# A two-layer recurrent and attention network on one core: three roots issued earlier, near products taken whole, keys and shared expert by pairs of blocks, the last five blocks of a scatter in the next stage

## The edit

It has five parts. (1) In the first stage the square roots of quarters 1 to 3 stand four blocks earlier in ScalarE's order. (2) In the projection stage queries and values of a block come from two matmuls of 512 columns in place of four of 256. (3) In the second half of that stage keys, feature sums and shared expert go by pairs of blocks: hidden products have 256 columns in place of 128, one bank for each half of the hidden rows, and the features of a pair stand behind its clamps. (4) The scatter in the projection stage ends after block 26 of 0 to 31; rows of the other five are loaded and sent at the start of the attention stage, the first expert rows are loaded only when these have landed, and the schedule of the experts starts at 44 in place of 17. (5) ScalarE writes the wrap-around and a copy of the head's K (or V) behind it into one tile, from which each near product is taken in one piece.

```diff
+SENT_EARLY = 27
@@ stage_norm_gate0_and_constants, scalar
-                        if (c + 2) % QC == 0:
-                            deviation((c + 2) // QC)
+                        if c + 2 + AHEAD < NC and (c + 2 + AHEAD) % QC == 0:
+                            deviation((c + 2 + AHEAD) // QC)
@@ stage_projections_and_routing, gpsimd
-                for j in range(NJ):
+                for j in range(SENT_EARLY):
                     pool.wait_ge(row_in[j % RING], 16 * (j // RING) + 16)
                     for n in range(TOPK):
                         pool.indirect_dma_start(xs_dram, ...)
@@ tensor
-                    for i in range(2):
-                        for d in range(KD):
-                            last = pe.matmul(qvp[b][:, i * D:(i + 1) * D], XT[:, d, j, :],
-                                             WQKV[:, d, 2 * i * D:2 * i * D + D], ...)
+                    for d in range(KD):
+                        last = pe.matmul(qvp[b].rearrange("p (s n) -> p s n", s=2), XT[:, d, j, :],
+                                         WQKV[:, d, :].rearrange("p (s n) -> p s n", n=D)[:, 0:3:2, :], ...)
...
+                def hidden(u):
+                    for m in range(KD):
+                        if u:
+                            pe.wait_ge(gate_ready, KD * (u - 1) + m + 1)
+                        for s, w in enumerate((w1s, w3s)):
                             for d in range(KD):
-                                last = pe.matmul(hp[b][:, s, m, :], w[:, d, m * P:(m + 1) * P], XT[:, d, j, :], ...)
+                                last = pe.matmul(hp[m][:, s, :], w[:, d, m * P:(m + 1) * P], XT[:, d, 2 * u:2 * u + 2, :], ...)
+                        last.then_inc(h_ready, 1)
+                for u in range(NJ // 2):
+                    keys(2 * u)
+                    keys(2 * u + 1)
+                    if u >= 1:
+                        sums(2 * u - 2)
+                        sums(2 * u - 1)
+                    if u >= 2:
+                        shared(2 * u - 4)
+                        shared(2 * u - 3)
+                    hidden(u)
@@ scalar
+                for u in range(NJ // 2):
+                    for j in (2 * u, 2 * u + 1):
+                        act.copy(K[:, :, j, :], by_head(kgp[j % 2])).then_inc(k_taken, 1)
+                    for j in (2 * u, 2 * u + 1):
+                        act.activation(low[j % 2][:], low[j % 2][:], ACT.Exp).then_inc(ex_ready, 1)
+                    if u >= 2:
+                        store_two(2 * u - 4)
+                    for m in range(KD):
+                        act.activation(th[u % 2][:, m, :], hp[m][:, 0, :], ACT.Tanh, scale=0.5).then_inc(th_ready, 1)
@@ vector
+                for u in range(NJ // 2):
+                    smaller(2 * u)
+                    smaller(2 * u + 1)
+                    for j in (2 * u, 2 * u + 1):
+                        if u:
+                            gates(u - 1, j % 2)
...
+                            tap(n, o)
+                        features(j)
@@ stage_experts_and_attention
-    START, END = 17.0, elapsed(STEPS * NH - 1)
+    START, END = 44.0, elapsed(STEPS * NH - 1)
@@ sync
+                for n, j in enumerate(range(SENT_EARLY, NJ)):
+                    if n >= RING:
+                        sp.wait_ge(sent[n % RING], 16 * TOPK * (n // RING))
+                    sp.dma_start(xr[n % RING], token_rows(xn1_dram, j)).then_inc(row_in[n % RING], 16)
+                sp.wait_ge(scattered, 1)
                 load_tokens(0, 0, True)
@@ scalar
-                    act.copy(wrap[which][:], slot[n % NSLOT][:]).then_inc(wrapped, 1)
+                    act.copy(lead[which][:, 0:HALF, :], slot[n % NSLOT][:]).then_inc(wrapped, 1)
+                    act.copy(lead[which][:, HALF:HALF + NJ, :], (K, V)[which][:, h, :, :]).then_inc(led, 1)
@@ gpsimd
+                for n, j in enumerate(range(SENT_EARLY, NJ)):
+                    pool.wait_ge(row_in[n % RING], 16 * (n // RING) + 16)
+                    for i in range(TOPK):
+                        pool.indirect_dma_start(xs_dram, ...)
...
+                pool.sem_inc(scattered, 1)
@@ vector
-                            for js, ks in back(K, h, 0, o):
-                                link(ve.tensor_tensor(prod[:, js, :], q[:, js, :], ks, ALU.mult))
+                                ve.wait_ge(led, 2 * h + 1)
+                            link(ve.tensor_tensor(prod[:], q, back(K, h, 0, o), ALU.mult))
```

More of the change, by code:

```diff
@@ L132, in stage_norm_gate0_and_constants @@
     QC = NC // QUARTERS
+    AHEAD = 4
     with Core(nc) as k:
@@ L803, in _, with stage_mix0 @@
                 take(NG - 1)
-def stage_mix0(nc, X, w_qkv, w_gate, ws1, ws2, ws3, ident, XN, G0, Y, XT, WQKV, WG, WS, LG, x1_dram,
+def stage_mix0(nc, X, w_qkv, w_gate, ws1, ws2, ws3, ident, XN, G0, Y, XT, WQKV, WS, LG, x1_dram,
                xn1_dram):
@@ L822, in stage_mix0 @@
         w_in = k.sem("f_w_in")
+        WG = k.sb("f_wg", [P, D // P, NE])
         LT = k.sb("f_lt", [NE, NJ, P])
@@ L1012, in stage_projections_and_routing @@
         fk = [k.sb(f"g_fk{b}", [P, D]) for b in range(2)]
-        th = [k.sb(f"g_th{b}", [P, KD, P]) for b in range(2)]
+        th = [k.sb(f"g_th{b}", [P, KD, 2 * P]) for b in range(2)]
         zs = [k.sb(f"g_zs{b}", [P, D]) for b in range(2)]
@@ L1026, in stage_projections_and_routing @@
         ie, ig = k.sb("h_ie", [P, NE]), th[1][:].rearrange("p m t -> p (m t)")[:, 0:NTL]
-        tri, ones = th[0][:, 0, :], th[0][:, 1, :]
+        tri, ones = th[0][:, 0, 0:P], th[0][:, 1, 0:P]
         ng, sa, ends, ex = k.sb("h_ng", [P, NE]), k.sb("h_sa", [P, NE]), k.sb("h_ends", [P, NE]), low[0][:, 0:NTL]
@@ L1031, in stage_projections_and_routing @@
         lg = [bank[n][:].rearrange("p (j e) -> p j e", e=NE) for n in range(2)]
-        hp = [bank[n][:].rearrange("p (s m t) -> p s m t", s=2, m=KD) for n in range(2)]
+        hp = [bank[m][:].rearrange("p (s t) -> p s t", s=2) for m in range(KD)]
         qvp = [bank[2 + b][:] for b in range(2)]
@@ L1066, in _ @@
                     sp.dma_start(xr[j][:], token_rows(xn1_dram, j)).then_inc(row_in[j], 16)
-                for j in range(RING, NJ):
+                for j in range(RING, SENT_EARLY):
                     sp.wait_ge(sent[j % RING], 16 * TOPK * (j // RING))
@@ L1107, in _ @@
                 for b in range(RING):
-                    pool.wait_ge(sent[b], 16 * TOPK * NJ // RING)
+                    pool.wait_ge(sent[b], 16 * TOPK * len(range(b, SENT_EARLY, RING)))
             @block.tensor
@@ L1126, in _ @@
                         pe.wait_ge(v_taken, j - 1)
-                    for i in range(2):
-                        for d in range(KD):
-                            last = pe.matmul(qvp[b][:, i * D:(i + 1) * D], XT[:, d, j, :],
-                                             WQKV[:, d, 2 * i * D:2 * i * D + D],
-                                             start=(d == 0), stop=(d == KD - 1))
+                    for d in range(KD):
+                        last = pe.matmul(qvp[b].rearrange("p (s n) -> p s n", s=2), XT[:, d, j, :],
+                                         WQKV[:, d, :].rearrange("p (s n) -> p s n", n=D)[:, 0:3:2, :],
+                                         start=(d == 0), stop=(d == KD - 1))
                     last.then_inc(qv_ready, 1)
@@ L1158, in shared @@
                 def shared(j):
-                    b = j % 2
-                    pe.wait_ge(gate_ready, j + 1)
+                    u, t, b = j // 2, j % 2, j % 2
+                    pe.wait_ge(gate_ready, KD * u + KD)
                     if j >= 2:
@@ L1164, in shared, with keys @@
                     for m in range(KD):
-                        last = pe.matmul(zp[b], th[b][:, m, :], w2s[:, m, :], start=(m == 0), stop=(m == KD - 1))
+                        last = pe.matmul(zp[b], th[u % 2][:, m, t * P:(t + 1) * P], w2s[:, m, :],
+                                         start=(m == 0), stop=(m == KD - 1))
                     last.then_inc(z_ready, 1)
-                for j in range(NJ):
+                def keys(j):
                     b = j % 2
@@ L1176, in _ @@
                     last.then_inc(k_ready, 1)
[L1177 to L1180, removed]
+                def hidden(u):
[3 more added lines that the diff above has]
+                        for s, w in enumerate((w1s, w3s)):
                             for d in range(KD):
-                                last = pe.matmul(hp[b][:, s, m, :], w[:, d, m * P:(m + 1) * P], XT[:, d, j, :],
+                                last = pe.matmul(hp[m][:, s, :], w[:, d, m * P:(m + 1) * P], XT[:, d, 2 * u:2 * u + 2, :],
                                                  start=(d == 0), stop=(d == KD - 1))
[L1184 to L1188, removed]
+                        last.then_inc(h_ready, 1)
[9 more added lines that the diff above has]
+                    hidden(u)
+                sums(NJ - 2)
                 sums(NJ - 1)
-                shared(NJ - 2)
+                shared(NJ - 4)
```

(85 more changed lines are left out.)

## The computation

```python
xn = layernorm(x);  s = s4d(xn)                         # layer 0
g = silu(xn @ weight.T + pooled(xn) @ disha)
x = x + s * g
xn = layernorm(x)                                       # layer 1
q, k, v = heads(xn @ Wqkv)                              # 8 heads of 32
offsets = [0, 1, 2, 4, ..., 2048]                       # 13 distances back
sc = einsum('bhsd,bhskd->bhsk', q, k[pos - offsets]) / sqrt(32)
tele = einsum('bhsk,bhskd->bhsd', softmax(where(pos >= offsets, sc, -inf)), v[pos - offsets])
conv = depthwise_causal_conv(v, conv_w)                 # 7 taps
fq, fk = elu(q) + 1, elu(k) + 1
low = (fq @ (fk.T @ v)) / (fq @ fk.sum(tokens) + 1e-6)
s = xn + (tele + conv + low) @ Wo
weights, indices = top_k(softmax(xn @ Wg), 4)           # 32 experts, at most 2048 tokens each
y = sum_over_experts(weight * (silu(xg @ w1) * (xg @ w3)) @ w2)
z = (silu(xn @ Ws1) * (xn @ Ws3)) @ Ws2                 # shared expert
x = x + s * silu(y + z)
```

## Baseline

| what | before |
|---|---|
| median of 3 runs | 1454.02 us |
| time of the profiled execution | 1451.28 us |
| its span in the profile | 1449.5 us |
| granted TensorE clock, mean of the span | 0.873 of full speed |
| PE (TensorE matmul) busy | 1060.1 us, 73% |
| DVE (VectorE) busy | 1135.2 us, 78% |
| POOL (GpSimd) busy | 598.6 us, 41% |
| ACT (ScalarE) busy | 497.7 us, 34% |

### Its profile

One profiled execution on the slowest core, in us unless ns is written; L12 is line 12 of the kernel. 1 busy time (PEld: TensorE's weight loads), 2 busy tenths in 40 slices (PEclk: granted clock), 3 DMA queues, 4 the chain that ended last, 5 costly groups with the idle time before them and its releaser, 6 DMA issues. The chain is left out here.

```text
span 1449.5 us, 23390 instructions
## 1 busy us (share of the span) xinstructions
PE 1060.1 (73%) x7440; PEld 801.9 (55%) x7440; DVE 1135.2 (78%) x2046; ACT 497.7 (34%) x1009; POOL 598.6 (41%) x444
## 2 busy tenths in 40 slices
PE   5646564564505998988579898989988998577776
PEld 4435454343402787887356565656666665355554
DVE  6779996963587787888587888889897989477776
ACT  4357675310043463333223323232323332223332
POOL 0100000007900147777307162534436180877775
PEclk9868888556756999999789999999999999789898
DMA  8136562999334114555456576757675767277765
GB/s 279 60 132 222 194 216 101 293 313 336 106 102 159 31 51 146 172 175 175 156 160 191 181 227 186 218 181 218 201 230 169 239 187 217 73 217 214 215 207 156
DMA packets 244967, 264.72 MB, mean 183 GB/s; under 512 B 22016, under 2 KB 229248, under 8 KB 242816
## 3 DMA queue, kind: packets, MB, share of 16 engines
q1 hardware_dynamic: 195808, 191.27, 42.3%
q10 hardware_dynamic: 36768, 38.54, 7.9%
q0 software_dynamic: 12288, 33.57, 7.3%
HBM read 166.57 MB, written 96.73 MB: 182 GB/s over the span
## 5 line engine op out<-in xcount | busy, mean ns | idle before, releaser
L1677 POOL TENSOR_TENSOR j_acc<-j_acc,j_pr 128x1024 f32<-128x1024 f32 x80 | 191.2, 2390 | 14.2 <-DVEq L1748 2.9
L1104 POOL DMA_INDIRECT slots_in<-g_xr,SIDX x128 | 144.7, 1130 | 70.7 <-issue 68.9
L1568 PEld LDWEIGHTS j_hp<-j_xT,j_wa 128*128 128x128 f32 x1280 | 156.6, 194 | 9.3 <-issue 5.9
L1568 PE MATMUL j_hp<-j_xT,j_wa 128*128 128x128 f32 x1280 | 157.2, 276 | 0.5 <-issue 0.5
L1832 POOL DMA_INDIRECT m_gt<-slots_out,GIDX x128 | 138.6, 1083 | 39.7 <-issue 38.7
L1677 POOL TENSOR_TENSOR j_acc<-j_pr 128x1024 f32<-128x1024 f32 x8 | 18.8, 2350 | 307.7 <-DVEq L1748 307.7
L1593 PE MATMUL j_slot<-V,SH 128*128 128x512 f32 x224 | 117.0, 642 | 23.5 <-DVE j_pr L1740 21.9
L1717 DVE TENSOR_REDUCE j_sc<-j_prod 128x32 f32<-128x1024 f32 x104 | 127.7, 1228 | 3.6
L1593 PE MATMUL j_slot<-K,SH 128*128 128x512 f32 x224 | 110.7, 612 | 17.9 <-PEq L1060 12.0
L1641 ACT COPY j_ob<-j_op 128x512 f32<-128x512 f32 x80 | 46.9, 586 | 193.6 <-PE j_op L1580 193.6
L557 PE MATMUL c_vtp<-ident,c_v 128*128 128x128 f32 x256 | 45.9, 354 | 90.4 <-DVE c_v L484 90.4
(11 more groups left out here) (298 smaller groups left out, 2425.1 us busy)
## 6 DMA issues: line engine op xcount, KB each, us to landing
j_wa<-in_L_ffn_W_dram SPq DMA_DIRECT2D x320, 128.0 KB
slots_in<-zero SPq DMA_DIRECT2D x20, 1024.0 KB, 5.3
j_xs<-slots_in SPq DMA_DIRECT2D x80, 256.0 KB, 3.1
j_wb<-in_L_ffn_W_dram SPq DMA_DIRECT2D x160, 128.0 KB, 2.5
slots_out<-j_ob ACTq DMA_DIRECT2D x80, 256.0 KB, 2.9
v_powers<-c_v SPq DMA_DIRECT2D x16, 1024.0 KB, 4.0
e_table<-padded_taps SPq DMA_DIRECT2D x32, 512.0 KB, 7.2
e_table<-v_powers SPq DMA_DIRECT2D x32, 512.0 KB, 6.2
```

Source lines behind the costliest of these rows:

```text
L1104: pool.indirect_dma_start(xs_dram, bass.IndirectOffsetOnAxis(SIDX[:, j, n:n + 1], 0), xr[j % RING][:], None, bounds_check=SLOTS - 1, oob_i ...
L1568: last = pe.matmul(hp[b][:, i, own], WA[b][:, t, i, d, :], xT[b][:, d, own], start=(d == 0), stop=(d == KD - 1))
L1677: pool.tensor_tensor(dst, first[:], PR[n % NPR][:], ALU.add).then_inc(folded, 1)
```

## Expected

The prediction took GpSimd's scatter and VectorE's loop over blocks to bound the projection stage's second half. It summed 1454 - 22 (projection stage) - 2 (roots) - 5 (attention stage) = 1425 us, range 1411 to 1440 us.

## Measured

The kernel now needs 1.4% less time.

The kernel after the change takes 1433.04 us (median of 6 runs, 1425.35 to 1435.62) against 1452.61 us before (median of 6 runs by its side): 19.6 us less, a ratio of 0.9861 with a 95% interval of 0.983 to 0.9893. The forecast was 1425 us, 1411 to 1440 us.

The account below looks back on a forecast made before the run.

Parts of the forecast that it names:

- The projection stage, forecast 22 us: Projection stage: scatter's end near 676 us, VectorE's near 678 us, stage's near 681 us; 22 us gained.
- the scatter leave the end of the stage: Projection stage: 20 of 128 issues leave, 20 x 1.40 = 28 us, putting the scatter's end near 676 us.
- near 701 us: Projection stage before the change: at one scatter DMA every 1.40 us, the 128th starts near 701 us.
- a stage that ends at 681 us: Projection stage after the change: VectorE ends near 678 us and the stage near 681 us.
- by pairs I expect most of the other 18 us to go: VectorE's projection loop: of 29.0 us waiting for keys, 11.1 fall at the start; pairs remove most of the rest.
- own work stays the same: VectorE's projection loop: its own work is unchanged, so only its waits can shrink.
- Some 5 us more from the wider query and value matmuls: Projection stage: wider query and value matmuls let VectorE end some 5 us earlier, beyond the saving by pairs.
- The roots, forecast 2 us: First stage: the roots are worth about 2 us.
- The attention stage, forecast 5 us: Attention stage: whole near products save some 0.2 us on each of 80, 16 us of VectorE; 5 us counted.
- only 5 of 16 us: Attention stage: TensorE is as full as VectorE and experts start 27 units later, so 5 of 16 us count.
- The way to a slower kernel: Attention stage: TensorE can't catch up, VectorE waits for shifted keys, stage grows over 25 us, 1456 us; slower: chance 0.03.

## Review

### Why the prediction was near in its sum and off in its terms

The measured gain of 19.6 us has three sources. Put one at a time on the kernel before and timed, near products taken whole gave 9.2 us (ratio 0.9942, 0.9919 to 0.9964) and the earlier roots 7.3 us (0.9957, 0.9934 to 0.9979); the late scatter and the loop by pairs gave 2.8 and 2.9 us, each within the error of nothing. The sum, some 22 us, agrees with 19.6 us. The traces before and after the whole change split it differently: 7.1 us in the first stage, 8.3 us in the projection stage and 4.9 us in the attention stage. The 8.3 us stand clear of what traces differ by there (229.3 to 230.1 us in three traces with this stage unchanged); the attention stage is less certain, as it varied from 539.3 to 545.4 us where it was unchanged.

So the main cause is that VectorE waits and works less on the way to the end of these three stages: 6.8 us less of waits for roots, 11 us less of work on the products of attention, and at the end of the projection stage 4.5 us less of idle time, as the scatter no longer ends it. The forecast had 22 of its 29 us in the projection stage. That the total still came into its range is in part luck: the projection stage gave 14 us less than forecast, the roots 5 us more, and the attention stage the forecast number from other terms.

- **The projection stage, forecast 22 us, measured 8.3 us in the trace.** The forecast had the scatter leave the end of the stage, which it did: with 108 issues its last one starts at 663 us, and VectorE ends at 685 us. Its pace was misread by a little: the row at 671.35 us before the change is the 104th issue, not the 107th, so an issue took 1.45 us up to there and not 1.40 us, and the 128th started not near 701 us but at

```profile
704.86 0.97 POOL L1104 DMA_INDIRECT slots_in<-g_xr,SIDX  x1 [0.31 <-issue]
```

  The 22 us were also counted from about 703 us, while the first product of attention stood at 711.93 us; by that mark a stage that ends at 681 us would have gained 31 us. Neither slip explains the miss. The step that failed is "by pairs I expect most of the other 18 us to go", and with it that VectorE's "own work stays the same". VectorE's loop over blocks went only from 149.5 to 145.1 us: its waits for keys inside the loop fell from 17.9 to 9.5 us, but its clamps of the keys (the minimum with zero) and the first taps of the convolution took 3.7 us more. In each pair the next keys stood on TensorE behind the hidden products, and these behind VectorE's own last gate; VectorE was then ready for the second clamp half a microsecond before its keys were copied. With the keys put ahead of the hidden products the waits fall to 0.4 us and the loop takes 129.7 us. With the scatter alone cut, and the old loop kept, the stage is 8.0 us shorter, so beside the cut the pairs give next to nothing. A part of what they save goes to ScalarE's last stores of shared-expert rows, which are held up by their own transfers: the idle of VectorE at the boundary was 5.0 us with the old order and 8.4 us with the new, and 6.1 us when these rows were sent two at a time.
- **"Some 5 us more from the wider query and value matmuls": none.** The first half of the projection stage, up to the first clamp of the loop, takes 67.7 us before and 68.4 us after. For one block, four matmul instructions of 512 columns take TensorE as long as eight of 256; the first row is from its timeline before:

```profile
514.88 1.89 PE L1129 MATMUL g_bank<-WQKV,XT 128*128 128x256 f32 x8
```

and this one from after:

```profile
514.80 1.88 PE L1131 MATMUL g_bank<-WQKV,XT 128*128 128x512 f32 x4
```

- **The roots, forecast 2 us, measured 7.1 us in the trace and 7.3 us alone.** The forecast gave no working for its 2 us. VectorE's own chain ends that stage; it waited 10.2 us for three roots before and waits 3.4 us after, and the difference of 6.8 us is nearly all of the gain.
- **The attention stage, forecast 5 us, measured 4.9 us in the trace, from other terms.** The forecast said that TensorE would let only 5 of 16 us through. VectorE's busy time there fell by 11 us, not 16, which is 0.14 us for each of the 80 products. With nothing but the near products changed it fell by 9.8 us, VectorE's waits for shifted keys and values grew by 3.6 us, and the kernel took 9.2 us less (5.2 to 11.8 us), so TensorE held back little. The whole change shows less in this stage, and in its trace the later start of the experts stands beside that loss: in the first 34 us TensorE is busy for 19.1 us, where it was busy for 30.2 of the first 37 us. The window of before, then that of after:

```profile
core 0: us, PE busy (x) PEld busy (x) DVE busy (x) ACT busy (x) POOL busy (x), PEclk, DMA share, GB/s
712.00:749.00 37.00, 30.20 (x135) 20.81 (x135) 33.98 (x41) 7.89 (x14) 0.00 (x0) 0.89 0.55 168
```

```profile
693.00:727.00 34.00, 19.13 (x31) 6.79 (x30) 32.05 (x33) 1.53 (x2) 19.68 (x20) 0.85 0.37 124
```

That the later start is the reason is argued, not shown: with the late scatter alone the stretch did not grow (539.9 us), and between traces the unchanged stage varies by more than this difference (539.3 to 545.4 us).
- **The way to a slower kernel, an attention stage longer by over 25 us, did not come up.** The stage is 4.9 us shorter. VectorE's waits for shifted keys and values there are 40.7 us after against 34.4 us before (both without the wait at the boundary), only 6 us more.
- Of the 22.9 us between the two traces, 2.5 us (-3.4 and +0.9) lie in stages where next to nothing changed; no part of the change is behind them as far as the runs tell. In the seven other traces the stages between the first and the projection stage took 405.7 to 407.7 us, and the last stage, unchanged in all eight, 188.6 to 202.2 us.

### What to carry to other kernels

Ask for each stage which chain ends last, and count only what that chain waits or works: here waits of VectorE for small roots were worth nearly as much (7 us) as 20 issues of a scatter that ran beside a loop of nearly equal length (8 us). When two chains are that close, cutting one gains only about their distance, here 8 us of the some 29 us that the 20 issues had taken. Grouping blocks by pairs hid a latency only where the next pair's first products stood ahead of what waits for this pair's last result in the queue of every engine; with the old order, the pairs saved 4 us where 18 us of waits had been. And a stage's length in one trace is a measure only beside how much it differs between traces that leave it alone: within 1 us for the projection stage here, but 14 us for the last stage.

### What the runs showed of the hardware

VectorE's clamps over 128x256 values took 0.29 us, but some of them 0.40 to 0.56 us while GpSimd was issuing indirect DMAs. In the changed kernel the last issue of the projection stage runs from 663.08 to 664.05 us, and the clamps around it read

```profile
662.83 0.29 DVE L1416 TENSOR_SCALAR g_low<-K 128x256 f32<-128x256 f32 x1
...
663.63 0.54 DVE L1416 TENSOR_SCALAR g_low<-K 128x256 f32<-128x256 f32 x1 [0.51 <-ACT K L1267]
...
671.53 0.29 DVE L1416 TENSOR_SCALAR g_low<-K 128x256 f32<-128x256 f32 x1 [0.51 <-ACT K L1267]
```

What counts is the moment at which a clamp begins. In all eight traces every clamp of the loop that began 0.55 to 0.69 us after the start of an issue took 0.40 to 0.56 us and ended 1.09 to 1.10 us after that start; those that began at most 0.47 us or at least 0.85 us after it took about 0.29 us. So GpSimd kept these clamps waiting until about 0.8 us into an issue of 0.97 us (an estimate: 1.09 less 0.29 us). The loop by pairs had 12 of its 16 second clamps begin at 0.55 or 0.62 us.

Over the loop the second clamps of a pair and the first taps cost VectorE 3.7 us more than before. With two clamps back to back and the keys ahead, no clamp began in that stretch and they took 0.29 us in the mean, and the 108 issues took GpSimd 124.6 us of busy time in place of 119.1 us. The Trainium skill, page "SBUF — State Buffer", section "Who interferes with whom", says that an instruction of VectorE in a mode that uses both of its port pairs, which a tensor_scalar such as these clamps can enter, and GpSimd exclude each other, and that whichever issues first makes the other wait for the whole instruction. The traces agree in that VectorE waits in one and GpSimd is busy for longer in the other; they differ in that only a part of an issue, up to 0.8 of its 0.97 us, kept a clamp waiting. That the clamps ran in this mode is not shown.
